# A transformer block on one core: ACT rounds the next input before it copies V

### Which function is being tuned?

```python
ada = (silu(cond) @ Wada.T + bada).reshape(B, 1, 6, C)
gamma1, gamma2, scale1, scale2, shift1, shift2 = [ada[:, :, i, :] for i in range(6)]

def attn(xin):
    q, k, v = split(xin @ Wqkv.T + bias)                 # 16 heads of 16
    qn = q / max(norm(q), 1e-12) * exp(min(scale_mul_log, log(100)))
    kn = k / max(norm(k), 1e-12)
    p = softmax(qn @ kn.T + mask)
    return (p @ v) @ Wproj.T + bproj

x = x + attn(ln(x) * (scale1 + 1) + shift1) * gamma1
h = gelu_tanh((ln(x) * (scale2 + 1) + shift2) @ Wfc1.T + bfc1)
out = x + (h @ Wfc2.T + bfc2) * gamma2
```

### What was edited?

In each attention round but the last, ACT first waits for `v_done`, makes `xm_hi`, and only then copies V. `v_out` still has its own wait for `v_done` in it.

```diff
@@ body of ACT @@
                 if 0 < stage < 3:
                     o_high(before, 1)
                 if stage < 3:
-                    v_out(after)
+                    v_done.wait(act, after)
                 if stage < 2:
                     xm_high(at.ahead(2), xm_ready, xm_hi_ready)
                 elif stage == 2:
                     xm_high(zero(), m_xm, m_hi)
+                if stage < 3:
+                    v_out(after)
                 exps(at, 1, 0, general)
                 values_out(at, 0)
                 exps(at, 1, 1, general)
```

### Where does the old version spend its time?

The page is one execution under the profiler, slowest core; times in us unless marked ns, Lnnn a source line. Parts: engine busy times, 40 slices in busy tenths (PEclk is TensorE's granted clock), DMA queues, the critical chain, the costliest instruction groups (busy, mean ns, idle before and its releaser), DMA issues.

```text
span 240.7 us, 6123 instructions
## 1 busy us (share of the span) xinstructions
PE 216.9 (90%) x2251; PEld 195.9 (81%) x2251; DVE 176.0 (73%) x481; ACT 138.6 (58%) x318; POOL 100.4 (42%) x93
## 2 busy tenths in 40 slices
PE   6499987989999999988987768999999999999993
PEld 5378666778788778876776658999999999999992
DVE  5598979987876788989887166585657885655575
ACT  2225598788989888888966770344343434252400
POOL 3150414129092744724073620638070717162563
PEclk9769999999999999999999997999999999999999
DMA  6999126000000000000000062000101010010102
GB/s 203 294 366 359 35 110 248 0 3 0 1 0 0 0 0 0 4 1 3 3 0 1 3 259 93 0 4 0 44 0 44 8 36 23 21 39 7 45 1 90
DMA packets 9077, 14.12 MB, mean 59 GB/s; under 512 B 688, under 2 KB 7248, under 8 KB 8928
## 3 DMA queue, kind: packets, MB, share of 16 engines
q1 hardware_dynamic: 8496, 13.51, 16.0%
q10 hardware_dynamic: 560, 0.35, 0.6%
HBM read 11.73 MB, written 2.13 MB: 58 GB/s over the span
## 4 chain that ended last, share of the span: by engine, by line
PE 64%; DVE 21%; ACT 6%; DMA 4%; issue 3%; SPq 1%; ACTq 0%; DVEq 0%
PE bank L970 48%; DMA row<-in_rows 4%; PE bank L1032 4%; PE bank L1003 3%; DVE qm_lo L731 2%; ACT wada L319 2%; PE bank L1040 2%; PE bank L1134 2%; PE bank L960 2%; DVE o L740 2%; PE bank L1017 2%; DVE o_lo L746 2%; DVE bn L647 2%; DVE n L701 1%; DVE xhat L680 1%
## 5 line engine op out<-in xcount | busy, mean ns | idle before, releaser
L347 ACT ACTIVATE prob<-bank,col 128x256 f32<-128x256 f32 x64 | 26.7, 472 | 45.2 <-PE bank L970 45.2
L461 POOL TENSOR_TENSOR hid_lo<-prob,hid_hi 128x512 fp32r<-128x512 f32 x16 | 20.8, 1320 | 53.0 <-DVE hid_hi L882 53.0
L970 PE MATMUL bank<-w_hi,hid_hi 128*128 128x256 f32 x128 | 36.9, 288 | 1.5 <-DVE hid_lo L885 1.5
L970 PE MATMUL bank<-xm_hi,w_hi 128*128 128x256 f32 x128 | 36.6, 286 | 1.2 <-ACT wada L319 1.2
L970 PE MATMUL bank<-w_hi,hid_lo 128*128 128x256 f32 x128 | 36.5, 285 | 0.0
L970 PE MATMUL bank<-w_lo,hid_hi 128*128 128x256 f32 x128 | 36.5, 285 | 0.0
L970 PE MATMUL bank<-xm_hi,w_lo 128*128 128x256 f32 x128 | 36.1, 282 | 0.0
L970 PE MATMUL bank<-xm_lo,w_hi 128*128 128x256 f32 x128 | 36.0, 282 | 0.0
L882 DVE CAST hid_hi<-prob 128x512 fp32r<-128x512 f32 x32 | 17.9, 577 | 15.6 <-PE bank L970 15.6
L970 PEld LDWEIGHTS bank<-w_hi,hid_hi 128*128 128x128 f32 x128 | 24.8, 194 | 1.7 <-issue 1.7
L287 ACT ACTIVATE xm<-bank,mod 128x128 f32<-128x128 f32 x64 | 24.0, 461 | 2.6 <-PE bank L960 1.8
(11 more groups left out here) (129 smaller groups left out, 551.1 us busy)
## 6 DMA issues: line engine op xcount, KB each, us to landing
gam<-gammas_scratch SPq DMA_DIRECT2D x4, 512.0 KB, 5.6
gam<-gammas_scratch SPq DMA_DIRECT2D x1, 2048.0 KB, 7.0
out<-xs SPq DMA_DIRECT2D x7, 256.0 KB, 2.2
xs<-in_x SPq DMA_DIRECT2D x3, 512.0 KB, 9.7
wada<-in_wadaT SPq DMA_DIRECT2D x2, 512.0 KB, 10.1
w_raw<-in_wfc1T SPq DMA_DIRECT2D x1, 1024.0 KB, 11.5
gam<-in_wfc2T SPq DMA_DIRECT2D x1, 1024.0 KB, 13.2
xs<-in_x SPq DMA_DIRECT2D x2, 256.0 KB, 5.8
```

The source lines that it names most:

```text
L347: last = nc.scalar.activation(hid[:, n, :], b_h[u][:, t * TOK:(t + 1) * TOK], ACT.Gelu_apprx_tanh, bias=col[:, COL_B1 + n:COL_B1 + n + 1])
L461: return nc.gpsimd.tensor_tensor(dst, whole, hi.bitcast(f32), ALU.subtract)
L970: last = nc.tensor.matmul(dst, a, w, start=start and n == 0, stop=stop and n == len(steps) - 1)
```

### How fast was the old version?

| | |
|---|---|
| median of 3 runs | 241.37 us (239.76 to 244.06) |
| the profiled execution | 242.93 us, its span 240.7 us, mean granted clock 0.979 |
| PE busy | 216.9 us, 90% of the span |
| DVE busy | 176.0 us, 73% |
| ACT busy | 138.6 us, 58% |
| POOL busy | 100.4 us, 42% |
| 56 to 122 us, attention rounds | of 66.0 us: PE 62.20, DVE 54.90, ACT 56.89, POOL 29.82 |
| chain that ended last | PE 64%, DVE 21%, ACT 6%, DMA 4%, issue 3% |

### What happened to the run time?

The kernel now needs 1.0% less time.

The changed kernel takes 239.23 us (median, 237.46 to 241.58), beside 241.61 us for the kernel before: a ratio of 0.990, with a 95% interval of 0.988 to 0.992, which is 1.9 to 2.9 us. The medians and ranges of the kernels count every execution; the ratios, and the comparisons by granted clock further down, leave out those that took over 1.5% longer than the fastest of their kernel.

What follows compares the result with a forecast made beforehand. A chain of waits through PE, DVE and, in one round, ACT was taken to set attention's pace, no single engine. From 0.14 + 0.36 = 0.5 us it took 0.6 us off 241.37, giving 240.8 us, range 239.4 to 242.2.

Steps and rivals of the forecast that it cites:

- The path: Attention rounds: ACT's high part about 0.5 us earlier, so DVE's low part, norms, scaled q and k and PE's transposes gain.
- What the prediction said would not lose: PE's projection, needing the bank that the copy of V empties: about 1 us of slack takes a 0.5 us delay.
- the strongest other way: Rounds with ACT on the chain: extra wait and later bank release cost 0.2 us each for seven rounds, 242.8 us; unlikely.
- the sum: Eight q and k transposes, 0.89 us when ready, took 1.03 and 1.25 us in two rounds: 0.5 us recoverable.
- in other rounds PE waits for the exponentials, which do not move: Rounds outside the two with late transposes: PE waits for ACT's exponentials, which start when they did, so no gain there.
- The bound: Upper limit of the gain: DVE's 1.5 us idle for the high part, in four of five rounds of the stretch.

### Why the prediction had the right path and a third of the size

The main cause of the 1% gain (239.23 us instead of 241.61) is that DVE gets the high part of the next input half a microsecond earlier, so that q and k are scaled by the time PE wants to transpose them. It is shown: with the swap kept on ACT and DVE alone made to wait for the copy of V as before, the kernel took 241.70 us beside 241.84 (ratio 0.995 to 1.003), and the attention rounds took as long as before to the hundredth (92.42 us up to round 6, where the changed kernel took 90.68).

- The path (high part on ACT, low part and norms on DVE, transposes on PE) was forecast and is what the runs show. In the changed kernel DVE's wait for the high part (1.5 us from 58 to 122 us before) is gone there, and PE's waits ahead of the transposes with it (1.2 us before).
- What the prediction said would not lose, did not: the copy of V comes 0.5 us later in its round, and the projection still began 1.07 us after its end in the round that it looked at. The slowdown that it named as the strongest other way (0.2 us per round from the extra wait and the later release of the bank) did not appear in any round: the worst was 0.04 us.
- The step that failed is the sum, which counted the late transposes of two rounds only: "0.14 + 0.36 = 0.5 us of DVE's lateness lies on the path", taken as 0.6 us. The attention rounds gave 1.77 us in the traces. In the two rounds that it counted it was nearly right: 0.14 and 0.45 us came of them. It left out three others. Round 0 gave about 0.5 us: DVE waited 1.34 us for the high part there (0.88 after), the copy of V was on the chain that ended last, and the chain stays with DVE from there to 47 us; I had read the stretch from 58 us on and stopped there, and the swap in round 0 alone gave 0.47 us in the trace. Round 2 gave 0.18 us, of the same kind as the two that were counted. And round 3 gave 0.49 us.
- Round 3 is a misreading, by the sentence "in other rounds PE waits for the exponentials, which do not move". The chain of waits named ACT's second pair of exponentials, which ended at 78.61, ahead of transposes at 78.70. But the code waits there for the first pair, which had ended at 77.15; the real releaser was the scaled q and k, done at about 78.5. In the changed kernel the transposes run while that pair is still under way, which rules it out.
- The bound "is the 1.5 us of waiting" was too low for the same reason: it left out round 0. With the 0.46 us that its wait lost it would have been 1.9 us, and nearly all of that came through. The prediction took a third of its bound, while four rounds of the stretch that it read gave 1.26 of 1.45 us.
- The clock was not in the prediction. In the profile of the kernel before it fell to half behind two idle stretches of PE (0.72 and 1.47 us, the second up to 145.59), and 24 matmuls took 4.4 instead of 2.9 us. In the changed kernel the same two idle stretches were there, of the same lengths, and the clock stayed up. The Trainium skill, TensorE: Matmul & The Clock Gate, Part 1, says that the clock gate's setting is either half or full, and that the number of matmuls at the lower one at the start of a kernel changes from run to run. This case agrees on the two levels, 0.50 and 1.00 in the short stretches, and here a stretch in the middle of the kernel comes and goes too: executions of the kernel before lie from 0.972 to 1.000.

What stays open is the rest: 1.9 to 2.9 us were measured and 1.77 us lies in the rounds. The candidate is that executions with a mean clock under 0.980 are rarer in the changed kernel, 7 of 27 beside 21 of 40; under 0.977 they are none of 27 beside 12 of 40. At a mean clock of 0.986 in both, 6 executions of before have a median of 240.75 us and 13 of the changed kernel 238.75 us, 2.0 us apart, which is less than the 2.4 us of all executions. But these are few. An estimate by resampling these 19 executions puts the difference between 1.5 and 2.6 us, so 1.77 and 2.4 us would both fit: it is not shown that the clock makes up the rest, nor that something else does. Why such executions are rarer isn't settled either. With 1.7 us of DVE work put back in round 0, and the later rounds undisturbed, they were 5 of 12, which fits a dependence on when the MLP begins as well as chance does; and with DVE held back the clock fell ahead of the MLP, in the last attention round.

### What carries over to other kernels?

When an engine runs two independent pieces in a row, put first the one whose reader is on the path. To find that reader, don't take the waits of one stretch: go through all rounds, the first too, since the same wait did not occur in two of the seven rounds, was worth under 0.2 us in two, and about 0.5 us in the other three, one of them the first. And where the chain of waits names an engine whose instruction ended just ahead of the waiting one, look up which count the wait asks for; here it was an earlier instruction, and the true releaser was what the change made faster. The Trainium skill, Perfetto Trace Analysis, Optimization Strategies, says it for PE: "optimize those engines that are blocking the critical path to keep the matmul engine going". This case agrees: half a microsecond off a wait of DVE, which was busy 73% of the span, gave 1.77 us over the attention rounds.

### What did the runs show that I had not expected?

- The attention rounds are very regular. In two traces of the changed kernel they took 105.07 us both times, and the parts of the change (the swap in round 0 alone, and in the later rounds alone) added to 1.80 beside 1.77 us for the whole, while whole executions of one kernel spread over 3 us. With the swap in round 0 alone, a difference of 0.47 us that ten executions could not resolve (ratio 0.995 to 1.003) was plain in one event of the traces.
- The same idle stretches of PE at the start of the MLP (0.72 and 1.47 us) were followed by about 3.5 us at half clock in the trace of the kernel before and by none in that of the changed one, and this cost 1.5 us.
